# A table scattered by GpSimd: one wait behind every group of seven in place of seven groups in flight

## The chip, the cores and the metric

The kernel runs on one core of one Trainium2 chip. The metric is the device time of one execution in microseconds (us). Before the change the median of three runs is 5731.6 us (5725.75 to 5733.04).

## What is computed

Two blocks of a graph network and a feed-forward layer stand one behind the other, on 6250 nodes of 256 features and 100000 edges. Both blocks use the same edges, but the first sums at the edge's source and reads at its destination, and the second sums at the destination, weighted:

```python
edge_index = jnp.stack([src, dst])
x = x + _L0_gnn_ref(_layernorm(x), edge_index, ...)      # twice: segment_sum(x[dst], src), dense, norm, silu
x = x + _L0_ffn_ref(_layernorm(x)[None], ...)[0]         # 8 experts, the top 2 of each node
x = x + _L1_gnn_ref(_layernorm(x), src, dst, edge_weight, ...)   # segment_sum(w * x[src], dst), dense, norm, gelu
x = x + _L1_ffn_ref(_layernorm(x)[None], ...)[0]         # feed-forward on the better half of the nodes
```

## The kernel before

The program is a row of stages, each a block of instruction streams for the five engines. At the end of a stage every engine drains and all meet at a barrier (the block's end, and behind it L2334, where semaphores are cleared); the next stage begins for all when the last is done. The stages are, in order: sort, sum0, gnn0, sum1, gnn1, route, moe_in, moe, moe_out, sum2, gnn2, half.

The sort stage computes where every edge belongs in two orders. The first order is used at once (sum0 and sum1 gather rows of the nodes with GpSimd's indirect DMAs, L889). For the second order, by destination, the records of the edges (two words of 4 bytes: node and weight) have to be moved to their places in a table in HBM, `table1`. That is the second scatter: 784 indirect DMAs of 128 records each, one record from each partition, at the addresses in `addr1`. It is needed only by sum2, which loads the table back at L809. Its DMAs are spread over three stages in which GpSimd has nothing else to do (L1263, L2344, L2347, L2352):

- gnn0 (`gnn_dense`, L1274): scatters 0 to 71. TensorE, ScalarE and VectorE work through 49 tiles of 128 nodes; SyncE writes the result h1 in seven blocks of 896 KB (`send_steps`, L622) and waits for their landing.
- gnn1 (`gnn_dense`): scatters 72 to 167. The same work with a residual that SyncE loads in 49 blocks of up to 128 KB (L1439), and with a layer norm behind it.
- moe (`ffn`, L1696): scatters 168 to 783. TensorE goes through 56 tiles of 256 rows, with a matmul chain up (L1835) and down (L1851); SyncE loads each tile (256 KB, L1755) and writes it back (256 KB, L1805), and loads an expert's weights in blocks of 1024 KB (L1766, L1770), each under a condition: only where the plan says that the expert is new to the slot. The stage ends when the last tile is written.

In all three `Scatter.run` (L1246) is GpSimd's whole stream. Groups of seven DMAs (`SE`) take turns at seven semaphores (`FLYING`); a group waits (L1253) until the group that last used its semaphore has landed, so that up to 49 DMAs are under way. Behind the last DMA GpSimd waits for all seven semaphores (L1259). Each landing adds 16 to its semaphore.

Of the kernel before, what the change touches and what calls it, by code (L numbers as in the profile page):

```python
# [24 lines left out]
P = 128  # L25
# [18 lines left out]
QW = CH  # L44
BLOCK = 112
BLOCKS = CH // BLOCK
SE = 7
FLYING = 7


MID = EC // 2
# [22 lines left out]
class Chain:  # L74
# [3 lines left out]
    def __init__(self, eng, sem):  # L78
        self.eng, self.sem, self.n, self.base = eng, sem, 0, 0
# [1150 lines left out]
def last_index(pool, value):  # L1230


    register = pool.alloc_register()
    pool.reg_mov(register, value)
    return register


class Scatter:


    def __init__(self, p, ctx, table, addr, rec):

        self.p, self.table, self.addr, self.rec = p, table, addr, rec
        self.s_sent = [p.sem(f"sc_s_sent{h}", ctx) for h in range(FLYING)]

    def run(self, pool, first, end):  # L1246

        sent, limit = [0] * FLYING, last_index(pool, P * QW - 1)
        for c in range(first, end):
            h = (c - first) // SE % FLYING  # L1250

            if (c - first) % SE == 0 and sent[h]:
                pool.wait_ge(self.s_sent[h], sent[h])  # L1253
            sent[h] += 16
            pool.indirect_dma_start(self.table, bass.IndirectOffsetOnAxis(ap=self.addr[:, c:c + 1], axis=0),  # L1255
                                    self.rec[:, c, :], None, bounds_check=limit,
                                    oob_is_err=False).then_inc(self.s_sent[h], 16)
        for h in range(FLYING):
            pool.wait_ge(self.s_sent[h], sent[h])  # L1259

# [1115 lines left out]
```

## Time and profile before

| | |
|---|---|
| median of the runs | 5731.6 us |
| the profiled execution | 5730.31 us, its span 5728.6 us |
| busy: TensorE, VectorE, ScalarE, GpSimd | 3820.7, 2884.0, 1154.6, 3360.9 us |
| GpSimd in the scatter | 777.8 us in 784 instructions |
| granted TensorE clock, mean | 0.818 |

The span is the time from the first to the last instruction of one execution on the chip, seen by the hardware profiler. Times are in us, the duration of one instruction in ns where it says so. PE is TensorE, DVE is VectorE, ACT is ScalarE, POOL is GpSimd, SP is SyncE; a q behind the name (POOLq) means the engine's sequencer, which takes instructions in order, runs ahead of the engine, and handles waits, branches and drains itself. POOL's busy time on an indirect DMA is the time that it takes to build the descriptors; the transfer comes behind it, and a landing is told in us from the start of the instruction. In a row of a timeline stand start, duration, engine, line, operation, what it writes and reads, the count, and in brackets the engine's idle time before it and what ended that; "issue" means that it waited for nothing that the profile shows.

### The profile page before, as it was taken

Reading aid. Unit: us, or ns where it says so; the run is one execution under the profiler, and the core shown is the slowest. Engines: PE = TensorE matmul, PEld = TensorE weight load, DVE = VectorE, ACT = ScalarE, POOL = GpSimd, SP = SyncE. Lnnn points to the kernel's source line nnn. Section 1 sums busy time; section 2 is a strip of 40 time slices with the busy share of each in tenths; the row PEclk is TensorE's granted clock in tenths of the full one; section 3 lists DMA queues with packets and bytes.
Section 4 is the critical chain, followed back from the end, with each engine's and each line's share of the span. In section 5 each row is a group of like instructions: output and inputs, shape, how many; then the busy total and the mean of one; then the engine's idle time right before and its main releaser. Section 6 shows DMA issues by size and latency. Waiting matters only on the chain. (4 is left out here: it accounts for less than half of the span.)

```text
span 5728.6 us, 69692 instructions
## 1 busy us (share of the span) xinstructions
PE 3820.7 (67%) x15559; PEld 2847.0 (50%) x15560; DVE 2884.0 (50%) x7129; ACT 1154.6 (20%) x3184; POOL 3360.9 (59%) x3405
## 2 busy tenths in 40 slices
PE   6599975555557556555573199999626666665559
PEld 2255544444445344444452188888514444444447
DVE  9988874444445544444464011111256655665841
ACT  0399950000002100000043022222120000000611
POOL 0000037777776777777773777777467777776121
PEclk9799987777778777777786599999858778777769
DMA  4200013333332333333320322232253333333420
GB/s 170 56 8 0 0 52 103 102 103 103 104 103 67 97 103 104 103 103 103 103 67 29 111 67 79 80 96 67 78 156 97 101 99 99 100 101 94 150 92 17
DMA packets 277312, 496.54 MB, mean 87 GB/s; under 512 B 86677, under 2 KB 170304, under 8 KB 277216
## 3 DMA queue, kind: packets, MB, share of 16 engines
q0 software_dynamic: 150720, 344.96, 21.1%
q1 hardware_dynamic: 125408, 149.48, 8.2%
q10 hardware_dynamic: 1088, 1.05, 0.1%
q8 instruction: 33, 0.54, 0.0%
q14 instruction: 63, 0.52, 0.0%
HBM read 487.10 MB, written 92.28 MB: 101 GB/s over the span
## 5 line engine op out<-in xcount | busy, mean ns | idle before, releaser
L957 PE MATMUL sum_sums<-sum_got,sum_onehot 128*128 x4992 | 1704.7, 510 | 1246.4 <-SPq L106 897.4
L889 POOL DMA_INDIRECT sum_got<-xn,edge_row x1568 | 1553.3, 991 | 1280.8 <-DVE edge_row L989 800.6
L957 PEld LDWEIGHTS sum_sums<-sum_got,sum_onehot 128*128 128x128 f32 x4992 | 1267.7, 262 | 1662.9 <-issue 1409.2
L1117 DVE TENSOR_TENSOR acc<-acc,sum_sums 128x257 f32 (+1 forms) x2496 | 1053.4, 422 | 1417.9 <-PE sum_sums L957 1064.6
L1255 POOL DMA_INDIRECT table<-rec,addr x784 | 777.8, 992 | 277.2 <-issue 237.9
L889 POOL DMA_INDIRECT sum_got<-h,edge_row x784 | 759.4, 969 | 250.8 <-issue 238.5
L303 PE MATMUL sort_placed<-acc 128*128 128x392 f16 x3144 | 525.1, 330 | 39.8 <-DVE acc L514 37.5
L1339 ACT ACTIVATE gnn_g_flip<-gnn_g_psflip 128x256 f32<-128x256 f32 x147 | 54.5, 371 | 2078.1 <-PE gnn_g_psflip L1314 2077.9
L1074 DVE TENSOR_TENSOR sum_onehot<-iota,edge_local 128x512 f32<-128x512 f32 x636 | 435.8, 686 | 13.8 <-PEq L2334 13.7
L303 PEld LDWEIGHTS sort_placed<-acc 128*128 128x128 f16 x3144 | 308.4, 98 | 256.9 <-issue 41.0
L1851 PE MATMUL moe_f_ps_y<-xb,moe_f_hT 128*128 128x256 f32 x1792 | 428.7, 382 | 0.0
L1835 PE MATMUL moe_f_ps_h<-moe_f_xT,xb 128*128 128x256 f32 x1792 | 425.1, 380 | 0.0
L1916 DVE TENSOR_TENSOR moe_f_y<-moe_f_ps_y,moe_b 128x256 f32<-128x256 f32 x112 | 42.3, 419 | 702.3 <-PE moe_f_ps_y L1851 702.3
L1851 PEld LDWEIGHTS moe_f_ps_y<-xb,moe_f_hT 128*128 128x128 f32 x1792 | 335.9, 190 | 56.1 <-issue 12.7
L1835 PEld LDWEIGHTS moe_f_ps_h<-moe_f_xT,xb 128*128 128x128 f32 x1792 | 337.8, 191 | 44.1
L526 DVE TENSOR_SCALAR acc<-edge_local,edge_row 128x784 f16<-128x784 f16 x784 | 328.7, 419 | 0.0
L245 ACT ACTIVATE acc<-acc,sort_spread 128x128 f16<-128x128 f16 x784 | 314.7, 401 | 12.3 <-DVE acc L524 6.4
L1883 ACT ACTIVATE moe_f_hT<-moe_f_ps_h,moe_b 128x256 f32<-128x256 f32 x448 | 187.7, 470 | 628.0 <-PE moe_f_ps_h L1835 628.0
L245 ACT ACTIVATE acc<-acc,sort_rec 128x128 f16<-128x128 f16 x784 | 302.4, 386 | 0.0
L524 DVE TENSOR_SCALAR acc<-edge_local,edge_weight 128x128 f16<-128x128 f16 x784 | 199.5, 254 | 56.9 <-PE sort_placed L303 3.4
L1079 DVE TENSOR_TENSOR sum_onehot<-sum_onehot,edge_weight 128x512 f32<-128x512 f32 x212 | 147.4, 695 | 25.8
L1329 PE MATMUL gnn_g_psout<-wT,gnn_g_flip 128*128 128x256 f32 x588 | 154.7, 386 | 2.4 <-ACT gnn_g_flip L1339 2.3
(458 smaller groups left out, 3062.0 us busy)
## 6 DMA issues: line engine op xcount, KB each, us to landing
xb<-in_L_ffn_W SPq DMA_DIRECT2D x112, 1024.0 KB
sum_got<-xn,edge_row POOLq DMA_INDIRECT x1568
moe_in<-acc SPq DMA_DIRECT2D x28, 512.0 KB, 9.0
moe_f_xin<-moe_in SPq DMA_DIRECT2D x56, 256.0 KB
moe_out<-moe_f_y SPq DMA_DIRECT2D x56, 256.0 KB
xn<-xb SPq DMA_DIRECT2D x14, 896.0 KB, 8.0
table<-rec,addr POOLq DMA_INDIRECT x784, 2.4
sum_got<-h,edge_row POOLq DMA_INDIRECT x784
```

The source lines that it names most:

```text
L245: nc.scalar.activation(hot[:, j, CH + part * P:CH + (part + 1) * P], hot[:, j, CH + 2 * P:CH + 3 * P], ACT.Copy, scale=value[:, bass.ds(n, ...
L303: mm = nc.tensor.matmul(placed[part][:, half, 0:CH // 2], hot[:, slot, CH + part * P:CH + (part + 1) * P], hot[:, slot, half * (CH // 2):( ...
L524: nc.vector.tensor_scalar(hot[:, j, CH + 2 * P:CH + 3 * P], numbers[:, 0:P], edge_lane[:, at], None, ALU.is_equal).then_inc(s_lane, 1)
L526: nc.vector.tensor_scalar(hot[:, j, 0:CH], numbers, edge_col[:, at], None, ALU.is_equal).then_inc(s_hot, 1)
L889: pool.indirect_dma_start(got[:, c % SU, 0:D], None, source, bass.IndirectOffsetOnAxis(ap=p.edge_row[:, c:c + 1], axis=0)).then_inc(s_got[ ...
L957: mm = nc.tensor.matmul(sums[k % 2][j], onehot[:, (k % QUARTERS) * HALF + j, :], flat(got[:, bass.ds(where[n % PLAN], 1), :]), start=True, ...
L1074: ins = v.tensor_tensor(out, number, local, ALU.is_equal)
L1117: v.tensor_tensor(a, a, sums[k % 2][j], ALU.add).then_inc(s_added[j], 1)
L1255: pool.indirect_dma_start(self.table, bass.IndirectOffsetOnAxis(ap=self.addr[:, c:c + 1], axis=0), self.rec[:, c, :], None, bounds_check=l ...
L1835: mm = nc.tensor.matmul(ps_h[j // 2][:, j % 2, :], w1[:, wk, kb, j * P:(j + 1) * P], xT[:, k, kb, :], start=(kb == 0), stop=(kb == KB - 1))
L1851: mm = nc.tensor.matmul(ps_y[k][:, blk, :], hT[:, k, j, blk * P:(blk + 1) * P], w2[:, wk, j, :], start=False, stop=(j == HB - 1 and blk == 1))
L1883: nc.scalar.activation(hT[:, k, j, :], ps_h[j // 2][:, j % 2, :], func, bias=bias).then_inc(s_act, 1)
```

## The change

The seven semaphores become one, to which every scatter of a stage adds 16. Behind each seventh scatter, and behind a stage's last, GpSimd waits until the semaphore has the count of all scatters issued so far in this stage. The numbers of scatters in the stages, their order, addresses and records stay.

```diff
-FLYING = 7
...
-        self.s_sent = [p.sem(f"sc_s_sent{h}", ctx) for h in range(FLYING)]
+        self.s_landed = p.sem("sc_s_landed", ctx)
 
     def run(self, pool, first, end):
 
-        sent, limit = [0] * FLYING, last_index(pool, P * QW - 1)
+        limit = last_index(pool, P * QW - 1)
         for c in range(first, end):
-            h = (c - first) // SE % FLYING
-
-            if (c - first) % SE == 0 and sent[h]:
-                pool.wait_ge(self.s_sent[h], sent[h])
-            sent[h] += 16
             pool.indirect_dma_start(self.table, bass.IndirectOffsetOnAxis(ap=self.addr[:, c:c + 1], axis=0),
                                     self.rec[:, c, :], None, bounds_check=limit,
-                                    oob_is_err=False).then_inc(self.s_sent[h], 16)
-        for h in range(FLYING):
-            pool.wait_ge(self.s_sent[h], sent[h])
+                                    oob_is_err=False).then_inc(self.s_landed, 16)
+            if (c - first) % SE == SE - 1 or c == end - 1:
+                pool.wait_ge(self.s_landed, 16 * (c - first + 1))
```

## Rows read from the trace of the kernel before

**Rows 1.** the page: span, chain of waits by engine, the group of scatters

```profile
span 5728.6 us, 69692 instructions
...
PE 3%; POOL 0%; DMA 0%; issue 0%; DVE 0%; DVEq 0%; SPq 0%
...
L1255 POOL DMA_INDIRECT table<-rec,addr x784 | 777.8, 992 | 277.2 <-issue 237.9
```

**Rows 2.** the waits of GpSimd: us in total, times, longest

```profile
POOL table L1255 <- issue: 237.9, 781, 0.3
```

**Rows 3.** gnn0, gnn1, moe: busy PE PEld DVE ACT POOL; clock, DMA share, GB/s

```profile
1800.00:1909.00 109.00, 80.65 (x392) 62.58 (x392) 61.06 (x157) 70.23 (x216) 75.10 (x72) 0.91 0.20 61
...
2920.00:3064.00 144.00, 84.18 (x392) 62.03 (x392) 93.75 (x263) 75.13 (x219) 104.14 (x96) 0.82 0.18 46
...
3261.00:4101.00 840.00, 830.58 (x3864) 705.22 (x3864) 98.24 (x225) 189.02 (x449) 598.60 (x616) 0.99 0.25 76
```

**Rows 4.** end of gnn0: last scatter, then sequencer instructions (ns; start)

```profile
1896.41 0.97 POOL L1255 DMA_INDIRECT table<-rec,addr  x1 [0.30 <-issue]
...
L1278 SPq COMPARE_BRANCH  x1: 38/38/38, 1901.8 to 1901.8; - x1
...
L1278 POOLq DRAIN  x1: 5932/5932/5932, 1902.1 to 1902.1; - x1
```

**Rows 5.** the end of gnn1: VectorE's last, the last scatter, GpSimd's drain

```profile
3030.94 0.47 DVE L572 RECIPROCAL n0rstd<-n0rstd 128x49 f32<-128x49 f32 x1 [0.40 <-ACT n0rstd L615]
...
3053.05 0.97 POOL L1255 DMA_INDIRECT table<-rec,addr  x1 [0.30 <-issue]
...
L1278 POOLq DRAIN  x1: 7884/7884/7884, 3055.4 to 3055.4; - x1
```

**Rows 6.** moe: scatters, final wait, drain, ends of TensorE and SyncE, next start

```profile
L1255 POOL DMA_INDIRECT table<-rec,addr x616: 969/972/981, 3261.4 to 4046.4; - x154
...
L1259 POOLq EVENT_SEMAPHORE  x3: 43/43/16458, 4032.1 to 4048.7; - x3
...
L1703 POOLq DRAIN  x1: 6337/6337/6337, 4048.9 to 4048.9; - x1
...
4090.63 7.17 PE L1851 MATMUL moe_f_ps_y<-xb,moe_f_hT 128*128 128x256 f32 x32
...
L1703 SPq DRAIN  x1: 7/7/7, 4101.0 to 4101.0; - x1
...
L2334 POOLq EVENT_SEMAPHORE  x2: 17/17/17, 4101.6 to 4101.7; - x2
...
4102.48 0.99 POOL L1683 DMA_INDIRECT moe_out_c_got<-moe_out,place_i  x1 [55.14 <-PEq L1641]
```

**Rows 7.** landing of scatters in gnn0, then of its last two (median)

```profile
DMA to landing us min/median/max: 2.1/2.4/5.3
...
table<-rec,addr POOLq DMA_INDIRECT x2, 4.8
```

**Rows 8.** timeline of the last stage: GpSimd released by VectorE

```profile
5564.10 0.87 DVE L2266 SCALAR_TENSOR_TENSOR xb<-half_f_y,share,xb 128x256 f32<-128x256 f32 x2
...
5565.25 0.97 POOL L2183 DMA_INDIRECT out<-xb,place_i  x1 [12.46 <-DVE xb L2266]
```

**Rows 9.** DMA of moe (packets, MB; issues, KB each), then of gnn0 and gnn1

```profile
q1 hardware_dynamic: 37120, 62.92, 22.8%
...
xb<-in_L_ffn_W SPq DMA_DIRECT2D x112, 1024.0 KB
...
moe_f_xin<-moe_in SPq DMA_DIRECT2D x56, 256.0 KB
...
moe_out<-moe_f_y SPq DMA_DIRECT2D x56, 256.0 KB
...
h<-xb SPq DMA_DIRECT2D x7, 896.0 KB
...
gnn_g_old<-in_x SPq DMA_DIRECT2D x48, 128.0 KB, 2.1
```


## The prediction

> **What bounds the kernel now.** I read the page first. GpSimd builds the scatter's descriptors for 777.8 us, and the idle time ahead of those 784 instructions is nearly all "issue" [rows 1]; the list of GpSimd's waits repeats it, 781 gaps of 0.3 us and nothing else inside a stage [rows 2]. So the 49 scatters that the old code lets fly never make it wait. The chain of waits holds 3% of the span, all in the last stage [rows 1], and says nothing of where the scatters run. What counts there is each of the three stages by itself: a stage ends for all engines when its last one is done, so I looked for who is last in each.
>
> The windows by stage give the scatter's shares: 72 in gnn0, 96 in gnn1, 616 in moe [rows 3]. Then the ends of the stages:
> - gnn0: the last scatter is built at 1896.41 + 0.97 = 1897.4. SyncE has its last write of h at 1901.8, and GpSimd is past its final waits at 1902.1; the scatter landed late, behind that write. GpSimd then drains for 5.9 us, to 1908.0, which ends the stage [rows 4]. GpSimd is last, SyncE 6 us earlier.
> - gnn1: VectorE is done at 3031.4, GpSimd builds until 3053.05 + 0.97 = 3054.0, is past its waits at 3055.4 and drains for 7.9 us, to 3063.3 [rows 5]. GpSimd alone sets this end, by 32 us.
> - moe: scatters from 3261.4 to 4046.4 + 0.97 = 4047.4, the final wait over at 4032.1 + 16.5 = 4048.6, drained at 4048.9 + 6.3 = 4055.2. TensorE works until 4097.8, and SyncE, which writes the last tile, is through at 4101.0, the end of the stage [rows 6]. Here GpSimd has 45.8 us to spare, and TensorE sets the end.
>
> **What the change does.** Behind every seventh scatter GpSimd waits until all that it has issued has landed. There are 10 such waits inside gnn0 (ten groups of seven and two more), 13 inside gnn1, 87 inside moe: 110. The wait behind each stage's last scatter was there before, as the final waits. Queued behind a waiting scatter is only the next scatter; nobody reads the table before L809 loads it back, two stages behind moe. No DMA is added, and SyncE's and ScalarE's queues are not touched. The six semaphores fewer and the lighter final wait I cost at nothing: the final waits that are already met take 0.04 us each [rows 6], on a path of 5730. That the waits hold for the whole group, not for part of it, follows from the count: it is always the total issued, so it can't be reached early.
>
> **One wait, quiet.** A scatter lands 2.1 us after its start at best [rows 7], so 2.1 - 0.97 = 1.13 after it is built. The final waits agree: 1.2 us after the last build in moe and, with the step to the drain, 1.4 in gnn1 [rows 5, 6]. From the release to the next build there is one near row: VectorE ends at 5564.97 and GpSimd, waiting, starts at 5565.25, 0.28 us [rows 8]. That replaces the ordinary gap of 0.30 [rows 2]. A quiet wait so adds 1.13 + 0.28 - 0.30 = 1.11 us.
>
> The Trainium skill (DMA: Bandwidth & Descriptors, Anatomy of one DMA — SWDGE path) puts about 2.0 us of fixed cost on a DMA, most of it the confirmation that the write has landed; by that a quiet wait would add 1.01 us, and the sum below with no contention at all would come to 62. It speaks against this change, as does the row of 2.1, which is what I use.
>
> **One wait, beside other transfers.** The longest landing is 5.3 us, the median 2.4, and the two scatters issued under the last write of h show 4.8 [rows 7]. In moe the DMA engines are busy 0.25 of the time at 76 GB/s [rows 3], 304 GB/s while busy: a 256 KB tile takes 0.86 us, a 1024 KB weight block 3.4. Of 112 tiles [rows 9] a wait of 1.13 us meets one with a chance of 112 x 2.0/840 = 0.27, and loses about half of it, 0.43. The queue moved 62.9 MB [rows 9]; less the tiles' 29.4 that is 32 blocks (112 are issued, each under a condition), met with 32 x 4.5/840 = 0.17 at 1.7 us each. Together 0.41; since blocks go out in pairs I take 0.5, so 1.6 us per wait in moe. In gnn0 the seven writes of h (896 KB, 3.0 us at that rate [rows 9]) are met with 7 x 4.1/97 = 0.30 at 1.5 us: 0.45, also 1.6 us. In gnn1 the 49 blocks of 128 KB [rows 9] take 0.4 us each: 49 x 1.6/111 = 0.7 at 0.2, so 1.25 us. These are estimates from the rows; the floor of 1.11 is the lower bound for each. The upper one is a dearer restart: after a stage's barrier GpSimd's first build comes 0.76 us behind its last semaphore (4101.7 to 4102.48 [rows 6]) instead of 0.28. I take 0.28, since a wait between instructions of one stage is what that row shows.
>
> **The sum.**
> - gnn0: 10 x 1.6 = 16.0 us later, so built at 1913.4. Then 1.13 for the landing (the write of h is long over), 0.25 to the drain (3055.4 - 3054.0 - 1.13 [rows 5]) and 5.9 of drain: 1920.7 against 1908.0. **+12.7**
> - gnn1: GpSimd is last by far, nothing hides it: 13 x 1.25. **+16.3**
> - moe: a group takes 7 x 1.27 + 1.6 = 10.5 us, so about 80 waits fall before 4101 and 7 behind, where nothing else moves: 80 x 1.6 + 7 x 1.11 = 135.8. The spare 45.8 us goes first, the rest is exposed: **+90.0**. That cover is TensorE's work; it is used up after about 29 of the 87 waits.
>
> Sum: +119.0 us. The profiled execution took 5730.3 us (span 5728.6 [rows 1]), the median of the runs is 5731.6, 1.3 more; 5731.6 + 119 = **5851 us**, 2.1% slower. A difference of 0.2%, 11.5 us, is about the least that a measurement of this kernel can tell from none; this is ten times that.
>
> **Rivals.**
> - *The waits are quiet.* The paused queue never has much in flight, and the bursts could be missed more often than I take it. At 1.11 us everywhere: gnn0 11.1 - 3.3 = 7.8 (the 3.3 is the late landing of before that goes away), gnn1 14.4, moe 96.6 - 45.8 = 50.8; +73, **5805 us**. For it: 2.1 is nearer the median of 2.4 than 5.3 is. Against: the 4.8 and 5.3, and the share of 0.25. By the skill's 2.0 us it would be 5794.
> - *A dearer restart.* At 0.76 us instead of 0.28, 110 x 0.48 = 53 more: **5904 us**. For it: the row after the barrier. Against: VectorE's release, which had held GpSimd for 12.5 us, still took 0.28 [rows 8].
> - *Not slower: TensorE's work hides moe.* It decides at 45.8/87 = 0.53 us per wait: below that the longest term is zero, gnn0 loses at most 10 x 0.5 - 3.3 = 2 and gnn1 6.5, so at most **5740 us**, inside 0.2%. It needs a group to be landed 0.55 us after its last build, as if the landing ran beside the build. Against: 2.1 as the minimum, and the final waits of 1.2 us and more.
> - *The wait doesn't hold.* GpSimd runs ahead: it reached the final wait in moe at 4032.1, when 15 us of building, some 12 scatters, still lay ahead [rows 6]. If the next group were built while the wait stands, the time stays at **5732 us**. Against: GpSimd's 12.5 us of standing still at a wait of the same form [rows 8].
>
> **Chances.** Forecast 0.77, its own range 5828 to 5878 (contention of 0.3 to 0.8 us per wait, a drain of 5.9 or 7.9 at each end). Quiet waits 0.10, dearer restart 0.08, hidden in moe 0.03, no holding 0.02. The range reaches to the quiet case below and most of the way to the restart above: 5805 to 5895. Slower by over 0.2% is 0.95, within 0.2% is 0.04, and 0.01 stays for faster, which no row supports.
>
> **What would show it.** In the list of GpSimd's waits the scatter waits on its own DMA about 110 times, 1.4 us on the mean in quiet stretches and at most 5; the gaps of 0.3 fall to about 670. gnn1 is longer by 14 to 18 us, gnn0 by 8 to 15, and moe ends by GpSimd's drain some 90 us after TensorE's last matmul, which itself stays 836 us behind the stage's start. Gaps near 1.9 us with a landing of 2.1 would mean the dearer restart; a moe stage that still ends with SyncE, or gaps that stay at 0.3, would make the prediction wrong.

## The result, and the profile after

The changed kernel takes 5870.9 us (median of 8 runs, 5865.0 to 5875.8), the kernel before in the same comparison 5727.5 (8 runs, 5725.5 to 5733.0): 143 us or 2.5% slower, ratio 1.0248 with a 95% interval of 1.0237 to 1.0260. The forecast was 5851, in a range of 5805 to 5895.

The profiled execution of the changed kernel took 5888.7 us, 18 more than its median, where that of before was 3 above its own. So the profile shows about 15 us more loss than the timed runs have. First the page (span, the group of scatters) and the waits of GpSimd, which answer to [rows 1, 2]; the scatter is now line 1249:

```profile
span 5887.0 us, 69683 instructions
...
L1249 POOL DMA_INDIRECT table<-rec,addr x784 | 776.6, 991 | 485.5 <-DMA table<-rec,addr 225.7
```

```profile
POOL table L1249 <- DMA table<-rec,addr: 225.7, 110, 6.2
POOL table L1249 <- issue: 219.8, 671, 4.2
```

110 waits on the scatters' own landing and 671 gaps of "issue" instead of 781: the counts forecast. The building itself costs the same, 776.6 us against 777.8. One thing doesn't fit: the longest "issue" gap is 4.2 us, where it was 0.3. In moe alone:

```profile
POOL table L1249 <- issue: 176.2, 528, 4.2
```

The windows of the three stages (us, busy PE, PEld, DVE, ACT, POOL; clock, DMA share, GB/s), to be read beside [rows 3]:

```profile
1800.00:1923.00 123.00, 80.15 (x392) 62.20 (x392) 61.17 (x156) 70.32 (x216) 73.03 (x72) 0.87 0.18 54
2936.00:3096.00 160.00, 84.49 (x392) 62.43 (x392) 93.68 (x263) 75.28 (x219) 103.89 (x96) 0.79 0.16 41
3294.00:4260.00 966.00, 830.89 (x3864) 705.41 (x3864) 98.50 (x225) 189.35 (x449) 599.68 (x616) 0.93 0.22 66
```

Each engine is as busy as before, GpSimd in gnn0 to 3% and the others to 1%, in a longer stage. So the lost time is idle time, and the waits of GpSimd on its own landing by stage (gnn0, gnn1, moe) say how much of it:

```profile
POOL table L1249 <- DMA table<-rec,addr: 21.8, 10, 4.0
...
POOL table L1249 <- DMA table<-rec,addr: 20.6, 13, 3.0
...
POOL table L1249 <- DMA table<-rec,addr: 183.3, 87, 6.2
```

For the stages' lengths I take the first scatter as the mark of the start. Its two rows in the kernel before, for gnn0 and gnn1:

```profile
L1255 POOL DMA_INDIRECT table<-rec,addr x72: 971/973/1278, 1800.6 to 1896.4; - x72
...
L1255 POOL DMA_INDIRECT table<-rec,addr x96: 971/972/1594, 2920.9 to 3053.0; - x96
```

And after: scatters and GpSimd's drain in gnn0, gnn1 and moe, then TensorE's last matmuls in moe and GpSimd's first instruction of the next stage (answering to [rows 4 to 6]):

```profile
L1249 POOL DMA_INDIRECT table<-rec,addr x72: 971/974/1278, 1801.7 to 1914.2; - x72
L1272 POOLq DRAIN  x1: 5937/5937/5937, 1916.5 to 1916.5; - x1
...
L1249 POOL DMA_INDIRECT table<-rec,addr x96: 971/974/1615, 2936.8 to 3085.4; - x96
L1272 POOLq DRAIN  x1: 7889/7889/7889, 3087.6 to 3087.6; - x1
...
L1249 POOL DMA_INDIRECT table<-rec,addr x616: 971/974/984, 3294.7 to 4252.9; - x154
L1697 POOLq DRAIN  x1: 4214/4214/4214, 4255.2 to 4255.2; - x1
...
4123.96 7.17 PE L1845 MATMUL moe_f_ps_y<-xb,moe_f_hT 128*128 128x256 f32 x32
...
4260.93 0.99 POOL L1677 DMA_INDIRECT moe_out_c_got<-moe_out,place_i  x1 [7.00 <-PEq L1635]
```

- gnn0, first scatter to the end of the drain: 1908.0 - 1800.6 = 107.4 before, 1922.4 - 1801.7 = 120.7 now. **+13.3** (forecast +12.7).
- gnn1: 3063.3 - 2920.9 = 142.4, now 3095.5 - 2936.8 = 158.7. **+16.3** (forecast +16.3).
- moe, first scatter to the end of the stage: 4101.0 - 3261.4 = 839.6, now 4255.2 + 4.2 - 3294.7 = 964.7. **+125.1** (forecast +90.0). TensorE is done at 4131.1, 836.4 behind the first scatter, as before (4097.8 - 3261.4); the stage now ends by GpSimd's drain, 128 us after TensorE.

Together 154.7 of the 158.4 us between the two spans. The miss is in moe. Single gaps in moe (start, duration, in brackets the idle time before it and what ended that):

```profile
3365.11 0.97 POOL L1249 DMA_INDIRECT table<-rec,addr  x1 [6.20 <-DMA table<-rec,addr]
...
4162.26 0.97 POOL L1249 DMA_INDIRECT table<-rec,addr  x1 [1.39 <-DMA table<-rec,addr]
...
4172.32 0.97 POOL L1249 DMA_INDIRECT table<-rec,addr  x1 [1.41 <-DMA table<-rec,addr]
...
4177.43 0.97 POOL L1249 DMA_INDIRECT table<-rec,addr  x1 [0.30 <-issue]
4181.37 0.97 POOL L1249 DMA_INDIRECT table<-rec,addr  x1 [2.96 <-issue]
```

There are three kinds. Behind 4131, where TensorE is done and only the last tile is still written, a wait takes 1.4 us: 1.13 + 0.28 of the forecast. The longest takes 6.2 us; the DMA view of that gap (3358.9 to 3365.1: packets, MB, share of the 16 engines' time) shows what passes:

```profile
q1 hardware_dynamic: 529, 1.45, 64.2%
q0 software_dynamic: 35, 0.00, 0.4%
```

SyncE's queue moves 1.45 MB of weights and tile in this gap, and 35 packets of scatters land among them. The third kind is new: 2.96 us as "issue", in the middle of a group, with no wait in the code there. Counted in the trace, these gaps stand behind the 113th, 226th, 339th, 452nd and 565th scatter of moe.

### The profile page after: what moved, and what is told of

It is laid out like the page before. It is cut to its first block and busy times, and to the rows that moved or that the text cites. A ratio compares the mean times of both kernels' runs of the same rounds, so it can differ in the third digit from the quotient of the medians.

```text
span 5887.0 us, 69683 instructions
## 1 busy us (share of the span) xinstructions
PE 3835.2 (65%) x15559; PEld 2853.3 (48%) x15560; DVE 2884.5 (49%) x7129; ACT 1155.3 (20%) x3184; POOL 3365.7 (57%) x3405
## 5 line engine op out<-in xcount | busy, mean ns | idle before, releaser
L956 PE MATMUL sum_sums<-sum_got,sum_onehot 128*128 x4992 | 1722.5, 515 | 1250.0 <-SPq L105 871.1
L1249 POOL DMA_INDIRECT table<-rec,addr x784 | 776.6, 991 | 485.5 <-DMA table<-rec,addr 225.7
L1845 PEld LDWEIGHTS moe_f_ps_y<-xb,moe_f_hT 128*128 128x128 f32 x1792 | 335.9, 190 | 56.1 <-issue 12.7
```

Source lines behind the costliest of these rows:

```text
L956: mm = nc.tensor.matmul(sums[k % 2][j], onehot[:, (k % QUARTERS) * HALF + j, :], flat(got[:, bass.ds(where[n % PLAN], 1), :]), start=True, ...
L1845: mm = nc.tensor.matmul(ps_y[k][:, blk, :], hT[:, k, j, blk * P:(blk + 1) * P], w2[:, wk, j, :], start=False, stop=(j == HB - 1 and blk == 1))
```

## The experiments

All ratios are against the kernel before, run beside each kernel on the same chip.

**Was it the number in flight, or the semaphore?** Two edits without the waits. Before with `FLYING = 7` made 2:

```diff
-FLYING = 7
+FLYING = 2
```

> The kernel before with two groups of seven in flight in place of seven (two semaphores in turn: a group waits for the last but one). Theory (the loss is the landing of a group's last scatter, which nothing covers when the next group waits for it): a landing took up to 6 us, the group built meanwhile takes 8.9, so no wait is left and the time is that of before, 5728 within 10 us. Rival (keeping few scatters in flight, or waiting often, costs something by itself): the waits are as many as after the change, 100 and more, and the time is nearer 5871, at least 5780.

And the changed kernel with its one semaphore, the wait at the stage's end alone:

```diff
-            if (c - first) % SE == SE - 1 or c == end - 1:
+            if c == end - 1:
```

> The changed kernel with its one semaphore, but a wait only behind a stage's last scatter. Theory (landing): the semaphore costs nothing, 5728 within 10 us. Rival (one semaphore that every scatter adds to is slower to add to, or to wait on, than seven): part of the 143 us is there without the inner waits, 5760 or more.

Measured: 5725.3 us, ratio 0.9997 (0.9988 to 1.0007), and 5725.7, ratio 0.9995 (0.9985 to 1.0005). The waits of GpSimd, two flying:

```profile
POOL table L1255 <- issue: 246.5, 781, 2.9
```

One semaphore, no wait:

```profile
POOL table L1249 <- issue: 254.5, 781, 4.9
```

Neither waits on a landing. With at most 14 scatters let out instead of 49 nothing is lost, so the loss doesn't come from the smaller number in flight: it comes from standing still until the *last* of a group has landed. And the single semaphore costs no time here. But the totals of "issue" are 8.6 and 16.6 us over the 237.9 of [rows 2], with gaps of 2.9 and 4.9: the odd gaps are there without any wait, hidden by TensorE in moe.

**Fewer waits.** The changed kernel with larger groups:

```diff
-SE = 7
+SE = 14
```

> The changed kernel with groups of 14: 5, 6 and 43 inner waits in gnn0, gnn1 and moe in place of 10, 13 and 87. Theory (each wait costs its landing, and moe first uses up some 46 us that TensorE's work covers): the change lost 143 us at the median, some 113 of it in moe, so 159 us of waits there or 1.8 each; 43 x 1.8 - 46 = 32 in moe, about 6 in gnn0 and 8 in gnn1: 5774, between 5762 and 5786. Rival (every wait lies on the path and costs the same, 143/110 = 1.3 us): 54 x 1.3 = 70, 5798.

```diff
-SE = 7
+SE = 28
```

> The changed kernel with groups of 28: 2, 3 and 21 inner waits. Theory: 21 x 1.8 = 38 us in moe stay under the 46 that TensorE covers, so moe costs nothing; gnn1 3 x 1.3 = 4, gnn0 0 to 2: 5732, between 5728 and 5740. Rival (every wait on the path at 1.3 us): 26 x 1.3 = 34, 5762.

Measured: 5766.5, ratio 1.0068 (1.0051 to 1.0084), and 5729.3, ratio 1.0003 (0.9994 to 1.0013). Groups of 14, waits and the windows of gnn0, gnn1, moe (POOL alone):

```profile
POOL table L1249 <- DMA table<-rec,addr: 93.0, 54, 5.6
...
1797.00:1908.00 111.00, 73.14 (x72) 0.90 0.20 59
2921.00:3072.00 151.00, 101.65 (x96) 0.81 0.17 44
3268.00:4137.00 869.00, 598.55 (x616) 0.98 0.24 73
```

Groups of 28, waits, and the drain in moe:

```profile
POOL table L1249 <- DMA table<-rec,addr: 45.0, 26, 5.4
...
L1697 POOLq DRAIN  x1: 4214/4214/4214, 4093.7 to 4093.7; - x1
```

This is the cover. Half of the waits cost not half of 143 us but 39 (5766.5 - 5727.8, the kernel before in these runs), and a quarter cost nothing that can be told: in moe GpSimd is drained at 4097.9 of a stage that ends at 4101. Its 45.8 us of spare time [rows 6] take the first waits whole. With groups of 14 a part is something else: a wait in moe takes 1.70 us on the mean there (72.9 / 43, counted in the trace) against 2.11 behind seven (183.3 / 87), which makes some 18 us over 43 waits, since fewer of them meet large transfers.

**What makes a wait in moe dear?** The weights' loads are cut to 8 columns (of W2 to two blocks of rows), so nearly all weights are left out; all else stays as it is:

```diff
-                sp.dma_start(w1[:, k, :, :], W1[bass.ds(e, 1)].rearrange("a (b p) h -> (a p) b h", p=P),
+                sp.dma_start(w1[:, k, :, 0:8], W1[bass.ds(e, 1), :, 0:8].rearrange("a (b p) h -> (a p) b h", p=P),
...
-                sp.dma_start(w2[:, k, :, :], W2[bass.ds(e, 1)].rearrange("a (b p) d -> (a p) b d", p=P),
+                sp.dma_start(w2[:, k, 0:2, 0:8], W2[bass.ds(e, 1), 0:2 * P, 0:8].rearrange("a (b p) d -> (a p) b d", p=P),
```

> The changed kernel, with the weight loads of the moe stage cut to 8 columns per row (of W2 the first two blocks of 128 rows), so that nearly all expert weights are left out; the instructions and their order stay. What is disputed: why a wait in moe costs more than the 1.11 us of a quiet one. Changed kernel 5871, kernel before 5728; moe pays about 1.7 us per wait there. Theory (the transfers beside it: a scatter's landing queues behind the weight blocks): without blocks only the 256 KB tiles are met, a wait costs 1.2 to 1.35 us, 87 x 0.4 = 35 us come back: 5835 (5820 to 5850), moe 925 to 940 us in its profile where the changed kernel's had 966, and no gap of GpSimd behind a group over 3.5 us. Rival (the excess is GpSimd's own, in its restart or in the queue that it fills): the time stays at 5871 (5860 to 5880) and the long gaps stay.

Measured: 5831.3, ratio 1.0179 (1.0162 to 1.0196). Waits in moe, and the bytes of SyncE's queue there (62.92 MB before):

```profile
POOL table L1249 <- issue: 174.8, 528, 3.6
POOL table L1249 <- DMA table<-rec,addr: 131.2, 87, 3.0
...
q1 hardware_dynamic: 24832, 29.63, 10.6%
```

Over the kernel before in these runs (5724.7) that is 106.6 us, where the changed kernel lost 143.4: some 37 us come back, 0.42 per wait, and no wait is over 3.0 us. So the dear part is the weight blocks passing. A mean wait is now 131.2 / 87 = 1.51 us, 0.11 over a quiet one of 1.40; this is what the 256 KB tiles cost, with what is left of the weight loads. The stage took 912 us in its profile, shorter than the 925 to 940 expected; that figure started from the profile of the changed kernel, which is 18 us above its median. The gaps of the third kind stay (3.6 at most).

**A wait behind every scatter.** The same kernel with `SE = 1`:

```diff
-SE = 7
+SE = 1
```

> The changed kernel with groups of one (SE = 1): GpSimd waits behind every scatter, 781 waits instead of 110 inside the stages. Theory (a wait costs a fixed 1.11 us whatever the group, and the transfers beside it are met each once, whatever the number of waits): a scatter takes 0.97 + 1.40 = 2.37 us in quiet stretches; gnn0 +79, gnn1 +105, moe 616 x 2.37 = 1460 and 90 to 160 for the transfers met, so 1550 to 1620 and 710 to 780 longer than before: 6620 to 6690 in all. Rival (the price hangs on how many scatters are in flight, a single one lands at 0.5 us behind its build): about 616 x 1.8 = 1110 in moe, 6080 in all. The five gaps ahead of each 113th scatter of moe that have no wait: by a count of scatters they stay there, by scatters still in flight they go.

Measured: 6667.7 us (one run). The waits in moe:

```profile
POOL table L1249 <- DMA table<-rec,addr: 968.8, 610, 6.0
...
POOL table L1249 <- issue: 14.8, 5, 3.0
```

A quiet wait costs the same behind one scatter as behind seven: the median in moe is 1.40 us here and 1.41 there. The mean is 1.59. Over 610 quiet ones of 1.40 that leaves 115 us for transfers met; with 87 waits it was 183.3 - 122 = 61. Seven times the waits meet the transfers only twice as dearly, as a fixed number of blocks would make it. And the five gaps of 3 us stand where they stood, though here never more than one scatter is in flight: they go by the count. Each stands right behind the 113th, 226th and so on of the stage, not ahead of it as the expectations have it.

**The gaps at every 113th scatter.** The changed kernel with the seven semaphores of before, one for each group in turn:

```diff
-        self.s_landed = p.sem("sc_s_landed", ctx)
+        self.s_landed = [p.sem(f"sc_s_landed{h}", ctx) for h in range(7)]
...
+            h = (c - first) // SE % 7
+            sent[h] += 16
...
-                pool.wait_ge(self.s_landed, 16 * (c - first + 1))
+                pool.wait_ge(self.s_landed[h], sent[h])
```

> The changed kernel with the seven semaphores of the kernel before, one for each group in turn; GpSimd still waits until each group has landed. What is disputed: the five gaps of about 3 us ahead of every 113th scatter in moe that no wait explains, in the changed kernel, with one semaphore and no waits, and (every 112th) with two semaphores, but not in the kernel before with seven. Theory A (they come with the use of few semaphores): the five go, about 15 us less than the changed kernel, 5856 (5850 to 5862). Theory B (they come with something else, such as the room in the queue at that count): 5871 (5865 to 5877), and the gaps stand at the same places.

Measured: 5865.9, ratio 1.0245 (1.0228 to 1.0262). Waits in moe, and the drain behind it:

```profile
POOL table L1251 <- DMA table<-rec,addr: 176.7, 87, 5.7
POOL table L1251 <- issue: 159.9, 525, 0.3
...
L1699 POOLq DRAIN  x1: 6337/6337/6337, 4222.0 to 4222.0; - x1
```

In the trace the gaps are gone (0.3 at most). The time doesn't show it: 5865.9 is nearer to the expectation of no change, and the interval, some 10 us to either side, is too wide to tell the cost of five gaps from none. So the same question was put where no wait adds its own spread: 40 scatters in each of gnn0 and gnn1, 704 in moe, and no wait inside the stages that holds, once with seven semaphores (before, the split changed) and once with one (the changed kernel with the wait at the end alone).

```diff
-FEW, MOST = 72, 168
+FEW, MOST = 40, 80
```

> The kernel before, with FEW, MOST = 40, 80: 40 scatters in gnn0 and in gnn1, 704 in moe, so that GpSimd is last in moe with no waits inside the stage and no transfer that it could wait for. Theory (each stage ends by its last engine): gnn0 6 us shorter (SyncE is next), gnn1 31 shorter (VectorE is next), moe 88 x 1.27 = 112 longer for GpSimd, of which 46 are covered: +66; with before at 5727 that is 5756 (5750 to 5763). Rival (GpSimd's spare time in moe is not what sets it): 5690, as with 67 and 139.

> The changed kernel without its waits inside the stages (one semaphore, the wait at the end alone), with FEW, MOST = 40, 80: 704 scatters in moe, GpSimd last there. Beside the run with seven semaphores and the same split it shows what the gap ahead of each 113th scatter costs, without the scatter of the waits. Theory A (the gaps are in every execution, and stand on the path as soon as GpSimd is last): six gaps of 2.7 us over an ordinary one, 16 us more than with seven semaphores: 5772 (5766 to 5779). Theory B (they are there in the profiled execution alone, or with one semaphore something else gains as much): the same as with seven, within 4 us.

Measured: 5754.4 (5745.5 to 5759.9), ratio 1.0046 (1.0032 to 1.0060), with seven; 5767.7 (5765.4 to 5773.9), ratio 1.0072 (1.0058 to 1.0086), with one. Seven semaphores: issue gaps, the window of moe (POOL 704 scatters), the drain:

```profile
POOL table L1255 <- issue: 237.9, 781, 0.3
...
3220.00:4128.00 908.00, 830.90 (x3864) 706.05 (x3864) 98.39 (x225) 189.02 (x449) 684.15 (x704) 0.96 0.23 70
...
L1703 POOLq DRAIN  x1: 7236/7236/7236, 4120.7 to 4120.7; - x1
```

One semaphore:

```profile
POOL table L1249 <- issue: 257.0, 781, 4.9
...
3222.00:4144.00 922.00, 830.95 (x3864) 706.18 (x3864) 98.31 (x225) 189.11 (x449) 684.10 (x704) 0.95 0.23 69
...
L1697 POOLq DRAIN  x1: 2172/2172/2172, 4141.4 to 4141.4; - x1
```

The gaps cost time in timed runs too, as soon as GpSimd is last: 13.3 us for six, and no run of the one kernel lies in the range of the other. By the profiles 257.0 - 237.9 = 19.1 us of gaps, less a drain that is 5.1 shorter, is 14.0, and the stage is 14 longer. The first of the two also shows the stages' ends: 5754.4 where 5756 was worked out from [rows 4 to 6].

**The stages one by one, timed.** The waits in gnn0 and gnn1 alone:

```diff
-            if (c - first) % SE == SE - 1 or c == end - 1:
+            if (first < MOST and (c - first) % SE == SE - 1) or c == end - 1:
```

> The changed kernel with the waits behind each seventh scatter in gnn0 and gnn1 alone; in moe only the wait at the end. What is tested: the split of the loss over the stages in timed executions. Theory (the terms of the stages add, as the profile of the changed kernel has them: gnn0 +13, gnn1 +16, moe the rest): 5727 + 30 = 5757 (5752 to 5762), moe 841 as before. Rival (the profile's stages don't hold for the timed runs, moe's term is smaller and the two others larger): over 5765.

Measured: 5756.5, ratio 1.0050 (1.0036 to 1.0064), 28.6 us over before (5727.9 in these runs; by the interval 21 to 37). 23 waits, and moe:

```profile
POOL table L1249 <- DMA table<-rec,addr: 43.9, 23, 4.0
...
3288.00:4129.00 841.00, 830.58 (x3864) 705.92 (x3864) 98.34 (x225) 189.03 (x449) 598.59 (x616) 0.99 0.25 76
```

So of the 143.4 us timed, 28.6 are gnn0 and gnn1 and 114.8 moe.

**A better split.** If GpSimd alone ends gnn1 and has time to spare in moe, the old kernel gains by handing scatters on:

```diff
-FEW, MOST = 72, 168
+FEW, MOST = 67, 139
```

> The kernel before, with FEW, MOST = 67, 139: 5 scatters leave gnn0 and 24 leave gnn1, all go to moe (645 there instead of 616). Theory (gnn1 ends by GpSimd alone, gnn0 by GpSimd for some 6 us, and in moe GpSimd has 45.8 us to spare): gnn1 is 24 x 1.27 = 30.5 us shorter and then ends with VectorE and GpSimd together, gnn0 up to 6 shorter, moe takes 29 x 1.27 = 37 us in its spare time and stays at 841: 5691 (5688 to 5700). Rival A (the spare time of moe isn't there, and what leaves gnn1 is paid in moe): 5728. Rival B (the stage gnn1 ends with another engine soon behind GpSimd): moe stays, gnn1 gains less than 15: above 5710.

Measured: 5692.9, ratio 0.9934 (0.9917 to 0.9950): faster than both kernels. The windows of gnn0, gnn1, moe:

```profile
1800.00:1902.00 102.00, 80.22 (x392) 62.24 (x392) 61.20 (x156) 70.33 (x216) 69.45 (x67) 0.94 0.21 65
2912.00:3025.00 113.00, 84.15 (x392) 62.00 (x392) 93.84 (x264) 75.22 (x219) 80.07 (x72) 0.91 0.21 58
3222.00:4063.00 841.00, 830.77 (x3864) 705.36 (x3864) 98.42 (x225) 189.36 (x449) 626.80 (x645) 0.99 0.25 76
```

gnn1 is 31 us shorter and gnn0 7, moe takes 29 scatters more and stays as long.

## Why the prediction was right, and where it was short

- **What bounds each stage: right.** GpSimd alone in gnn1, GpSimd by a little in gnn0, TensorE with 45.8 us to spare in moe. The two other splits, both timed within 5 us of what these ends give (31.8 us gained where 36.5 was worked out, and 26.5 lost where it was 29), and the groups of 28 bear it out.
- **The quiet wait: right.** 1.39 to 1.41 us in the trace against 1.13 + 0.28. The dearer restart (0.76 us, a gap near 1.9) is refuted by these rows, and so is the rival in which the wait doesn't hold. The Trainium skill (DMA: Bandwidth & Descriptors, Anatomy of one DMA — SWDGE path) has about 2.0 us of fixed cost for a DMA; the landing of 2.1 [rows 7], counted from the start of the instruction, agrees to 0.1 us.
- **gnn0 and gnn1: right**, 29.0 forecast, 28.6 timed. In gnn1 the waits cost 20.6 - 13 x 0.305 = 16.6 us more than ordinary gaps (237.9 / 781 = 0.305 us each [rows 2]), against 16.3. In gnn0 the agreement is in part luck: the scatters run 112.5 - 95.8 = 16.7 us longer, against 16.0, but the waits cost 21.8 - 10 x 0.305 = 18.8, and GpSimd's building, 2.1 us shorter in this stage (73.03 against 75.10 [rows 3]), gives the rest back.
- **moe, 135.8 us of waits less 45.8 of cover: the mechanism right, the sum short by 25 us of the timed 115** (by 35 in the profile). Two terms of it were too small:
  - *The contention.* "I take 0.5" was too little. Without the blocks a wait is 0.11 over the quiet one (0.12 was forecast for tiles); the blocks add 0.42 in timed runs, 0.60 in the profile ((183.3 - 131.2) / 87), where 0.29 was worked out and 0.38 left by the rounding up. In the profile the waits cost 183.3 - 87 x 0.305 = 156.8 us more than ordinary gaps, 21 over the forecast. It is the price of meeting a block that was too low, not the chance: counted in the trace, 14 of the 87 waits in moe take 3.8 to 6.2 us. That is a share of 0.16, against the chance of 0.17 in the forecast; but these lose 3.7 us over a quiet wait on the mean, not 1.7. Such a gap can hold more than one block: 1.45 MB passed in the longest. That the chance came out is in part luck, since with groups of 14 only three of the 43 waits are that long.
  - *The gap behind every 113th scatter*, which the sum doesn't have: 176.2 - 528 x 0.305 = 15.2 us in the profile, less a drain of 4.2 instead of 6.3, so 13. The timed 13.3 for six gaps already has the 5.1 us in it by which the drain was shorter there; (13.3 + 5.1) x 5/6 = 15.3, less the 2.1 of this drain, is 13 as well. "The six semaphores fewer and the lighter final wait I cost at nothing" is the step that failed; the trace of before shows no such gap, and with TensorE last it would not have cost anything.
  - Together 21 + 13 = 34 of the 35 us in the profile. In the timed runs 13 of the 25 are the gaps by this estimate, and some 12 are left for contention; the intervals of the runs that this rests on are about as wide. What moves the profile of the changed kernel 18 us above its median wasn't separated.
- **The rival of quiet waits everywhere (5805)** fell with the blocks. "Not slower" fell with the quiet wait, which adds 1.1 us, twice the 0.53 at which that rival decides. Groups of 28 show its mechanism at work: there are 21 waits in moe then, and all are hidden.

## What to carry to other kernels

A wait for the last of what is in flight cost a landing and a restart here each time, however many were issued, while a wait on a group further back cost nothing. So price it per wait, and for the waits that meet a large transfer on the same DMA engines take the length of the bursts that really pass, not of half a block. Find first, stage by stage, what covers the engine: the first waits in moe were free and those in gnn1 were paid whole, and half of the waits cost a quarter of the time. Look also for work that can move from a stage in which its engine is last to one in which that engine has time to spare: here 29 scatters handed on gained 32 us, while fewer semaphores or fewer scatters in flight, without the waits, changed nothing in the time.

## What the runs showed of the hardware

- GpSimd's drain goes by the scatters that it has built: 5932 ns behind 72 [rows 4] and 7884 behind 96 [rows 5], 82 each. In moe with one semaphore the count starts anew at each gap: 4214 / 82 = 51 = 616 - 5 x 113, and 2172 / 82 = 26 = 704 - 6 x 113. That the gaps and the drain belong to one bookkeeping of GpSimd's DMAs is inferred from this.
- With two semaphores there are gaps too, behind the 113th, 225th, 337th, 449th and 561st scatter of moe (counted in the trace, 1.7 to 2.9 us). With seven there is none, yet the count starts anew as well: 6337 / 82 = 77 behind 616 and 7236 / 82 = 88 behind 704 leave 539 and 616, both multiples of 77. Two more drains in moe, with two flying (behind 616) and with the better split (seven semaphores, behind 645):

```profile
L1703 POOLq DRAIN  x1: 4622/4622/4622, 4055.1 to 4055.1; - x1
```

```profile
L1703 POOLq DRAIN  x1: 8706/8706/8706, 4049.4 to 4049.4; - x1
```

- The first is 56 = 616 - 5 x 112; the second is 106, so behind 645 the last start was still at 539 and the count doesn't simply start anew every 77. One reading fits every drain and every gap in moe: the count runs to 113, and then falls by 113 with one semaphore, by 112 with two and by 77 with seven. That is inferred from these numbers, and no run shows the queue itself. Why GpSimd stands still with one or two semaphores and not with seven stays open. A landing isn't the whole of it: with a wait behind every scatter, where nothing else of its own is in flight, the gap is still 2.96 us, 1.55 over a quiet wait.
- The Trainium skill gives room for descriptors of 16 KiB per partition (SBUF — State Buffer, SBUF size: 192, 224, or 256?), 16 B for one descriptor (DMA: Bandwidth & Descriptors, Terms) and 9 write descriptors per engine for one transfer of 1 MiB to 128 partitions (the same page, The descriptor swizzle). If a scatter of 128 records takes as many and the room of one partition serves one engine, an estimate from these is 1024 / 9 = 113.8 scatters, which fits a queue that is full behind 113; no run here shows either condition.
